# Cross-attention and FFN on eight cores: wk's first chunk moved ahead of x of batch 1, and the order at tiles 4 to 6 changed

## The chip, the cores and the metric

One Trainium2 chip, all 8 cores. Every core runs the same program on its own two of the 16 batches; nothing is exchanged between cores. The time is the device time of the slowest core, in microseconds (us). The profile shows one execution, on its slowest core unless another is named. TensorE has two clock levels, 2.4 GHz (granted clock 1.00) and 1.2 GHz (0.50).

## The reference

```python
def _L0_xattn_ref(x, attention_mask, k_cache, v_cache, Wq, bq, Wk, bk, Wv, bv):
    Q = jnp.einsum('bqe,fe->bqf', x, Wq) + bq
    K_new = jnp.einsum('bqe,fe->bqf', x, Wk) + bk
    V_new = jnp.einsum('bqe,fe->bqf', x, Wv) + bv
    ...  # K_new, V_new take the place of the cache's last 112 rows
    scores = jnp.einsum('bqe,bke->bqk', Q, K) * scale + attention_mask
    attn = jax.nn.softmax(scores, axis=-1)
    return jnp.einsum('bqk,bke->bqe', attn, V)

def _L0_ffn_ref(x1, w_up_q, w_up_scale, b_up, ...):
    w_up = dequant4bit(w_up_q, w_up_scale).T          # (q - 7.5) * scale
    y1 = x1 @ w_up + b_up + x1 @ w_up_lora_a @ w_up_lora_b
    x2 = jax.nn.relu(y1)
    w_down = dequant4bit(w_down_q, w_down_scale).T
    return x2 @ w_down + b_down + x2 @ w_down_lora_a @ w_down_lora_b

x = x + _L0_xattn_ref(_layernorm(x), mask, ctx, ctx, Wq, bq, Wk, bk, Wv, bv)
x = x + _L0_ffn_ref(_layernorm(x), w_up_q, ..., w_down_lora_b)
```

x is 16 x 112 x 512, the context 16 x 375 x 512, the hidden size of the FFN is 2048, the rank of the low-rank terms 16. All is float32.

## The kernel before

Each engine has its own instruction list, in the order in which the code is written; semaphores tie the lists together. Where float32 accuracy is wanted at the faster product rate, a matrix is split in a high part (ScalarE copies it with rounding: `wk_hi`, `w_hi`, hidT's first half) and a low part (VectorE subtracts: `wk_lo`, `w_lo`, hidT's second half), and three products stand for one.

**Start.** SyncE issues nearly all loads on one queue, in this order: x of batch 0, x of batch 1 (224 KB each), wk in four chunks of 256 KB, wq in two parts, cols, then k's context, masks, wv, v's context, scales and the quantised weights. VectorE takes the sums of x of batch 0, then of batch 1 (`ln_sums`, L495), then norms both (L505). TensorE meanwhile runs idle products on a matrix of zeros (`keep_clock`, L742), WARM[0] = 11 of them, transposes x of batch 0 (L750), runs WARM[1] = 1 idle product, transposes batch 1, runs WARM[2] = 1, and starts on k (`project`, L766, 48 products of 128x224, then 48 more for q). k needs x_hi of both batches (three of the four halves for the first products) and `wk0_hi`, the high part of wk's first chunk, which VectorE copies (L640) as soon as it has landed. v's context (L822 reads it) lands at about 28 us.

**FFN.** 16 tiles of 128 hidden units. For tile n, TensorE does `lora_down_a(n)` (L885, needs hid_lo of tile n), `down(n)` (L894, six products, needs w_lo of tile n), then `up(n + 3)` (from tile 7 on L867, needs w_lo of tile n + 3) and `lora_up(n + 3)` (L876; at tile 8 it needs the third quarter of lora_b_up, split by L386 and L620). ScalarE's list per tile is `hidden(n)` (L413, L414), then `weights_high` of a tile three ahead (L404, needs the dequantised weights). VectorE's is `hid_low(n)` (L613), `weights_low` (L607), and the dequantising of later tiles (`dequantise_down`, L600, two tiles at once; `dequantise_up`, L590). The order of these calls at each n is written out by hand.

Of the kernel before, what the change touches and what calls it, by code (L numbers as in the profile page):

```python
# [33 lines left out]
KT = E // P  # L34
H, R, BLOCK = 2048, 16, 64
HT = H // P
# [6 lines left out]
LORA_B_UP, LORA_B_DOWN = 0, H  # L43
# [2 lines left out]
COL_BQ, COL_BK, COL_BUP = 0, KT, 2 * KT  # L46
COLS = 2 * KT + HT
ZEROS = 512
WARM = (11, 1, 1, 2, 2)
NP = HT // 2  # L50
HID_SLOTS = 4
WHOLE = 7
# [7 lines left out]
def build(nc, x, mask, ctx_k, ctx_v, w_qkv, cols, rows, scale_up, scale_down, lora, q_up_down, out):  # L60
    with ExitStack() as ctx:
# [169 lines left out]
        def load_w(engine, stage, m, i, sems):  # L231

            first, end = W_PARTS[m][i]
            engine.dma_start(flat(stage[:, first:end, :]), w_qkv[m, :, first * E:end * E]).then_inc(sems[i], 16)

        @block.sync
        def _(sp):
            def load_kctx(b):
                sp.dma_start(k_raw[:, b, :, S:KPAD], ctx_k[b]).then_inc(s_kctx[b], 16)

            def load_mask(b):
                sp.dma_start(logits[0:S, b, 0:KEYS], mask[b]).then_inc(s_mask[b], 16)

            def load_vctx(b):
                sp.dma_start(v[:, b, 1:VT, :],
                             ctx_v[b, P - S:VROWS, :].rearrange("(p t) e -> p t e", t=VT - 1)).then_inc(s_vctx[b], 16)
                sp.dma_start(v[S:P, b, 0, :], ctx_v[b, 0:P - S, :]).then_inc(s_vctx[b], 16)

            def load_scale_up(i):
                part = slice(*SCALE_PARTS[i])  # L250
                sp.dma_start(scale_up_sb[:, part, :], scale_up[:, part, :]).then_inc(s_scale_up[i], 16)

            def load_lora(i):
                part = slice(i * LORA_PART, (i + 1) * LORA_PART)
                sp.dma_start(lora_raw[:, part], lora[:, part]).then_inc(s_lora[i], 16)

            def load_first_q(which, done):
                sp.dma_start(pairs[0][0][:, :, which, :],
                             q_up_down[0:2, :, which, :].rearrange("n p e -> p n e")).then_inc(done, 16)

            def load_q(i):
                if i == 3:
                    sp.wait_ge(kproj, KT)
                elif i == 4:
                    sp.wait_ge(scored, NB)
                elif i == 6:
                    sp.wait_ge(vproj, NB)
                elif i == 7:
                    sp.wait_ge(qproj, KT)
                sp.dma_start(pairs[i][0][:].rearrange("p n w e -> p n (w e)"),  # L270
                             q_up_down[2 * i:2 * i + 2].rearrange("n p w e -> p n (w e)")).then_inc(s_q[i], 16)

            for b in range(NB):
                sp.dma_start(x_in[0:S, b, :], x[b]).then_inc(s_x[b], 16)
            for i in range(KT):
                load_w(sp, wk_raw, 0, i, s_wk)
            for i in range(2):
                load_w(sp, wq_raw, 1, i, s_wq)
            sp.dma_start(cols_sb[:], cols).then_inc(s_cols, 16)
            load_kctx(0)  # L280
            load_mask(0)
            load_w(sp, wv_raw, 2, 0, s_wv)
            load_kctx(1)
            sp.dma_start(rows_sb[0:S, 0, :], rows[0].partition_broadcast(S)).then_inc(s_rows[0], 16)
            load_mask(1)
            load_vctx(0)
            load_vctx(1)
            load_scale_up(0)
            sp.dma_start(lora_raw[:, LORA_A_UP:LORA_COLS], lora[:, LORA_A_UP:LORA_COLS]).then_inc(s_lora_a, 16)
            load_first_q(0, s_q_up)  # L290
            sp.dma_start(scale_down_sb[:], scale_down).then_inc(s_scale_down, 16)
            load_first_q(1, s_q_down)
            load_lora(0)
            load_scale_up(1)
            load_q(1)
            load_q(2)
            load_lora(1)
            load_q(3)
            load_scale_up(2)
            load_q(4)  # L300
            load_lora(2)
            load_q(5)
            load_scale_up(3)
            load_lora(3)
            load_lora(4)
            load_q(6)
            sp.dma_start(rows_sb[0:S, 1, :], rows[1].partition_broadcast(S)).then_inc(s_rows[1], 16)
            load_q(7)
            sp.wait_ge(out_done, 1)
            sp.dma_start(out[0], y[0:S, 0, :]).then_inc(s_out, 16)  # L310
            sp.wait_ge(out_done, 2)
            sp.dma_start(out[1, :, 0:E // 2], y[0:S, 1, 0:E // 2]).then_inc(s_out, 16)
            sp.wait_ge(s_out, 48)
# [25 lines left out]
        def _(act):  # L339
# [43 lines left out]
            def b_up_high(i):  # L383
                act.wait_ge(s_lora[i], 16)
                part = slice(i * LORA_PART, (i + 1) * LORA_PART)
                act.activation(lora_b_up[:, part], lora_raw[:, LORA_B_UP + i * LORA_PART:LORA_B_UP + (i + 1) * LORA_PART],  # L386
                               ACT.Copy).then_inc(b_up_hi, 1)
# [73 lines left out]
            for n in range(HT):  # L461
                hidden(n)
                if n == 1:
                    act.wait_ge(z_copied, 2 * NB)
                    act.activation(flat(z_split[0][:]), flat(zT[:]), ACT.Copy).then_inc(z_hi, 1)
                elif n == 2:
                    weights_high(2)
                    weights_high(3)
                    b_up_high(1)
                elif n == 3:  # L470
                    weights_high(4)
                    weights_high(5)
                elif n == 4:
                    weights_high(6)
                    weights_high(7)
                elif n > 4 and n + 3 < HT:
                    weights_high(n + 3)
                if n == 4:
                    b_up_high(2)
                elif n == 8:  # L480
                    b_up_high(3)
                elif n == 9:
                    act.wait_ge(s_lora[4], 16)
                    act.activation(lora_b_down[:], lora_raw[:, LORA_B_DOWN:LORA_B_DOWN + E],
                                   ACT.Copy).then_inc(b_down_hi, 1)
# [7 lines left out]
        def _(dve):  # L493
# [122 lines left out]
            def b_low(tile, at, i, n, high, needed, done):  # L616

                dve.wait_ge(high, needed)
                part = tile[P // 2:P, i * n:(i + 1) * n]
                dve.tensor_tensor(part, lora_raw[P // 2:P, at + i * n:at + (i + 1) * n], raw(part),  # L620
                                  ALU.subtract).then_inc(done, 1)
# [61 lines left out]
            for n in range(HT):  # L683
                hid_low(n)
                if n == 0:
                    dequantise_up(3)
                elif n == 1:
                    dequantise_down(1)
                    dequantise_up(4)
                    weights_low(2)  # L690
                elif n == 2:
                    weights_low(3)
                    b_low(lora_b_up, LORA_B_UP, 1, LORA_PART, b_up_hi, 2, b_up_lo)
                    dequantise_down(2)
                    dequantise_up(5)
                    weights_low(4)
                elif n == 3:
                    dve.wait_ge(z_hi, 1)
                    dve.tensor_tensor(flat(z_split[1][:]), flat(zT[:]), raw(flat(z_split[0][:])),
                                      ALU.subtract).then_inc(z_lo, 1)  # L700
                    dequantise_down(3)
                    dequantise_up(6)
                    weights_low(5)
                    dequantise_up(7)
                elif n == 4:
                    weights_low(6)
                    weights_low(7)
                    b_low(lora_b_up, LORA_B_UP, 2, LORA_PART, b_up_hi, 3, b_up_lo)
                    dequantise_down(4)
                    dequantise_up(8)  # L710
                    dequantise_up(9)
                elif n + 3 < HT:
                    weights_low(n + 3)
                    if n % 2 == 0 and n + 4 < HT:
                        dequantise_down(n // 2 + 2)
                    if n + 5 < HT:
                        dequantise_up(n + 5)
                if n == 8:
                    b_low(lora_b_up, LORA_B_UP, 3, LORA_PART, b_up_hi, 4, b_up_lo)
                elif n in (13, 14):  # L720
                    add_bias(n - 13)
                elif n == 12:
                    b_low(lora_b_down, LORA_B_DOWN, 0, E, b_down_hi, 1, b_down_lo)
# [292 lines left out]
```

## Time and profile before

| | before |
|---|---|
| median of 2 runs | 100.14 us (99.84 to 100.44) |
| the profiled execution | 100.46 us |
| its span, slowest core (core 2) | 98.7 us |
| spans of the 8 cores | 96.5 to 98.7 us |
| TensorE busy | 90.6 us (92% of the span) |
| VectorE, ScalarE busy | 74.8 and 46.7 us |
| DMA | 18.32 MB, 186 GB/s over the span |

In the trace, a row of the order of time gives start, length, engine, line, operation, tiles and count; square brackets at its end give how long the engine sat idle before it, and for whom. The chain that ended last is read back from the last instruction. Matmul rows overlap, since they are pipelined: the distance of their starts is the pace.

### The profile page before, as it was taken

The page shows a single profiled execution, that of the slowest core. Times are in us where ns is not written, and L with a number is a line of the kernel's source. Part 1 is how long each engine was busy: PE and PEld are TensorE (multiplying, and loading weights), DVE is VectorE, ACT ScalarE, POOL GpSimd, SP SyncE. Part 2 cuts the span into 40 slices and gives each one's busy share as a digit, 9 for nine tenths or more (in the row PEclk, how much of TensorE's full clock was granted, in tenths as well). Part 3 has the DMA queues.
Part 4 walks back from the last instruction along what each step waited for, and adds up shares of the span by engine and source line. Part 5 has one row for each costly group of instructions (what it writes and reads, how often), then busy time and mean ns, then how long its engine had stood idle before and what let it go on. Part 6 is the DMA issues. An engine that isn't in the chain of part 4 may idle for free.

```text
span 98.7 us, 1472 instructions; the slowest of 8 cores (96.5 to 98.7 us)
## 1 busy us (share of the span) xinstructions
PE 90.6 (92%) x546; PEld 75.3 (76%) x547; DVE 74.8 (76%) x131; ACT 46.7 (47%) x94; POOL 3.5 (4%) x14
## 2 busy tenths in 40 slices
PE   5974999999999999999999999939999999999970
PEld 2342899998795667969998889838888998889750
DVE  0393995818973559699999999989899998981480
ACT  5014784619534016037982727176492947633200
POOL 4050000000000020200000000000000000000000
PEclk9999669999999999999999999999999999999999
DMA  1889999998899999999999998761000000000005
GB/s 34 208 218 292 331 350 336 288 184 215 202 204 317 315 230 297 357 296 274 243 276 350 315 214 296 309 229 55 0 0 0 0 0 7 0 0 0 0 5 181
DMA packets 7750, 18.32 MB, mean 186 GB/s; under 512 B 816, under 2 KB 2544, under 8 KB 7616
## 3 DMA queue, kind: packets, MB, share of 16 engines
q1 hardware_dynamic: 7616, 18.13, 62.8%
q10 hardware_dynamic: 128, 0.11, 0.4%
q8 instruction: 4, 0.07, 0.3%
q14 instruction: 2, 0.02, 0.1%
HBM read 17.78 MB, written 0.46 MB: 185 GB/s over the span
## 4 chain that ended last, share of the span: by engine, by line
PE 63%; DVE 18%; DMA 8%; ACT 5%; issue 2%; SPq 1%; ACTq 0%
PE ps L894 14%; PE ps L766 12%; PE ps L867 11%; DMA wk_raw<-in_w_qkv 8%; PE ps L801 6%; PE ps L822 6%; DVE w_real L600 5%; PE ps L787 5%; DVE w_lo L607 4%; ACT w_hi L404 4%; DVE w_real L590 3%; PE ps L885 2%; PE ps L840 2%; PE ps L848 2%; DVE hidT L613 2%
## 5 line engine op out<-in xcount | busy, mean ns | idle before, releaser
L894 PE MATMUL ps<-w_hi,hidT 128*112 128x512 f32 x60 | 21.2, 394 | 0.0
L404 ACT ACTIVATE w_hi<-w_real 128x1024 fp32r<-128x1024 f32 (+1 forms) x16 | 13.6, 869 | 14.4 <-DVE w_real L600 10.4
L607 DVE TENSOR_TENSOR w_lo<-w_real,w_hi 128x1024 fp32r<-128x1024 f32 (+1 forms) x16 | 15.7, 988 | 1.5 <-ACT w_hi L404 1.3
L867 PE MATMUL ps<-z_split,w_hi 128*128 128x224 f32 x72 | 12.5, 274 | 0.0
L894 PEld LDWEIGHTS ps<-w_hi,hidT 128*112 128x112 f32 x60 | 10.5, 174 | 2.5
L867 PEld LDWEIGHTS ps<-z_split,w_hi 128*128 128x128 f32 x72 | 11.5, 191 | 1.0 <-issue 0.2
L894 PE MATMUL ps<-w_lo,hidT 128*112 128x512 f32 x30 | 11.8, 393 | 0.0
L590 DVE SCALAR_TENSOR_TENSOR w_real<-q_raw,scale_up_sb 128x512 f32<-128x512 int32 x16 | 10.8, 685 | 0.0
L867 PE MATMUL ps<-z_split,w_lo 128*128 128x224 f32 x36 | 9.9, 274 | 0.0
L600 DVE SCALAR_TENSOR_TENSOR w_real<-q_raw,scale_down_sb 128x1024 f32<-128x1024 int32 x8 | 9.8, 1221 | 0.1
L413 ACT ACTIVATE hidT<-ps,cols_sb 128x224 fp32r<-128x224 f32 x16 | 7.1, 441 | 4.5 <-PE ps L876 4.5
L859 PE MATMUL ps<-zT,w_real 128*128 128x224 f32 x40 | 8.4, 352 | 0.0
L613 DVE TENSOR_TENSOR hidT<-hid_raw,hidT 128x224 fp32r<-128x224 f32 x16 | 6.2, 388 | 2.4 <-ACT hid_raw L414 2.3
L859 PEld LDWEIGHTS ps<-zT,w_real 128*128 128x128 f32 x40 | 7.5, 189 | 0.4
L742 PE MATMUL ps<-zeros 128*128 128x512 bf16 x16 | 6.6, 553 | 1.2 <-POOL zeros L318 1.1
L766 PE MATMUL ps<-xT,wk_hi 128*128 128x224 f32 x32 | 6.1, 330 | 1.6 <-DVE wk_hi L640 1.5
L885 PE MATMUL ps<-hidT,lora_a_down 128*32 128x224 f32 x32 | 5.8, 266 | 1.5 <-DVE hidT L613 1.5
L414 ACT ACTIVATE hid_raw<-ps,cols_sb 128x224 f32<-128x224 f32 x16 | 7.1, 445 | 0.0
L766 PEld LDWEIGHTS ps<-xT,wk_hi 128*128 128x128 f32 x32 | 5.4, 242 | 2.1 <-issue 2.1
L867 PEld LDWEIGHTS ps<-z_split,w_lo 128*128 128x128 f32 x36 | 6.9, 192 | 0.0
L894 PEld LDWEIGHTS ps<-w_lo,hidT 128*112 128x112 f32 x30 | 5.2, 175 | 0.9
L822 PE MATMUL ps<-v,pT 128*112 128x256 f32 (+1 forms) x18 | 5.9, 460 | 0.0
(96 smaller groups left out, 145.3 us busy)
## 6 DMA issues: line engine op xcount, KB each, us to landing
q_raw<-in_q_up_down SPq DMA_DIRECT2D x7, 1024.0 KB, 19.4
lora_raw<-in_lora SPq DMA_DIRECT2D x5, 256.0 KB, 19.1
k_raw<-in_ctx_k SPq DMA_DIRECT2D x2, 528.0 KB, 11.3
wk_raw<-in_w_qkv SPq DMA_DIRECT2D x4, 256.0 KB, 7.7
wq_raw<-in_w_qkv SPq DMA_DIRECT2D x2, 512.0 KB, 8.8
wv_raw<-in_w_qkv SPq DMA_DIRECT2D x1, 1024.0 KB, 11.3
v<-in_ctx_v SPq DMA_DIRECT2D x2, 512.0 KB, 12.3
q_raw<-in_q_up_down SPq DMA_DIRECT2D x2, 512.0 KB, 17.2
```

The lines of the kernel that those rows point to most:

```text
L404: act.activation(w_part(0, n, part), w_real(n)[:, part, :], ACT.Copy).then_inc(w_hi, 1)
L413: act.activation(hidT[0][:, slot, :], ps[:, HID[slot], 0:T], ACT.Relu, bias=bias)
L590: dve.scalar_tensor_tensor(w_real(n)[:, 0, :].rearrange("p (k h) -> p k h", k=KT), q_raw(n)[:, 0, :].rearrange("p (k h) -> p k h", k=KT), ...
L600: dve.scalar_tensor_tensor(real[:, :, 1, :], raw_tile[:, :, 1, :], -ZERO_POINT, scale_down_sb[:].unsqueeze(1).broadcast_to([P, 2, E]), ALU ...
L607: dve.tensor_tensor(w_part(1, n, part), w_real(n)[:, part, :], raw(w_part(0, n, part)), ALU.subtract).then_inc(w_lo, 1)
L613: dve.tensor_tensor(hidT[1][:, slot, :], hid_raw[:, slot, :], raw(hidT[0][:, slot, :]), ALU.subtract).then_inc(hid_lo, 1)
L766: mm = pe.matmul(ps[:, banks[f], 0:T], w[i][:, k, f * P:(f + 1) * P], xT[j][:, k, :], start=(k == 0 and (i, j) == PASSES[0]), stop=(k == K ...
L822: mm = pe.matmul(ps[0:S, AV[b][half], 0:E // (b + 1)], pT[:, b, t * S:(t + 1) * S], v[:, b, t, part], start=(i == 0), stop=(i == VT - 1))
L859: pe.matmul(ps[:, HID[n % HID_SLOTS], 0:T], w_real(n)[:, 0, k * P:(k + 1) * P], zT[:, k, :], start=(k == 0), stop=False)
L867: pe.matmul(ps[:, HID[n % HID_SLOTS], 0:T], w_part(a, n, 0)[:, k * P:(k + 1) * P], z_split[b][:, k, :], start=(k == 0 and (a, b) == PASSES ...
L885: mm = pe.matmul(ps[0:2 * R, LORA_V, 0:T], a_both, hidT[b][:, n % HID_SLOTS, :], start=(n == 0 and b == 0), stop=(n == HT - 1 and b == 1))
L894: mm = pe.matmul(ps[0:S, ACC[b], :], hidT[a][:, n % HID_SLOTS, rows_of(b)], w_part(c, n, 1), start=(n == 0 and (a, c) == PASSES[0]), stop= ...
```

## The change

Three edits. SyncE issues wk's first chunk between x of batch 0 and x of batch 1. The idle products in front of, between and behind the transposes of x become 14, 3 and 4. In the FFN, at tile 4 VectorE leaves out the third quarter of lora_b_up and the dequantising of up of tile 9, and does them at tile 5, together with the low part of tile 8; ScalarE's third quarter of lora_b_up moves from tile 4 to tile 5 too.

```diff
-WARM = (11, 1, 1, 2, 2)
+WARM = (14, 3, 4, 2, 2)
...
             for b in range(NB):
                 sp.dma_start(x_in[0:S, b, :], x[b]).then_inc(s_x[b], 16)
-            for i in range(KT):
+                if b == 0:
+                    load_w(sp, wk_raw, 0, 0, s_wk)
+            for i in range(1, KT):
                 load_w(sp, wk_raw, 0, i, s_wk)
...
                 elif n == 4:
                     weights_high(6)
                     weights_high(7)
-                elif n > 4 and n + 3 < HT:
+                elif n == 5:
+                    b_up_high(2)
+                    weights_high(8)
+                elif n > 5 and n + 3 < HT:
                     weights_high(n + 3)
-                if n == 4:
-                    b_up_high(2)
-                elif n == 8:
+                if n == 8:
                     b_up_high(3)
...
                 elif n == 4:
                     weights_low(6)
                     weights_low(7)
-                    b_low(lora_b_up, LORA_B_UP, 2, LORA_PART, b_up_hi, 3, b_up_lo)
                     dequantise_down(4)
                     dequantise_up(8)
+                elif n == 5:
+                    b_low(lora_b_up, LORA_B_UP, 2, LORA_PART, b_up_hi, 3, b_up_lo)
                     dequantise_up(9)
+                    weights_low(8)
+                    dequantise_up(10)
```

Lines below the first edit move by two to six in the changed kernel. SyncE's list at its start, before:

```order
L274 DMA x_in<-in_x 112x512 x2
L234 DMA wk_raw<-in_w_qkv 128x512 x4
L234 DMA wq_raw<-in_w_qkv 128x1024 x2
L279 DMA cols_sb<-in_cols 128x24
L239 DMA k_raw<-in_ctx_k 128x4x264
```

And now:

```order
L274 DMA x_in<-in_x 112x512
L234 DMA wk_raw<-in_w_qkv 128x512
L274 DMA x_in<-in_x 112x512
L234 DMA wk_raw<-in_w_qkv 128x512 x3
L234 DMA wq_raw<-in_w_qkv 128x1024 x2
L281 DMA cols_sb<-in_cols 128x24
L239 DMA k_raw<-in_ctx_k 128x4x264
```

x of batch 1 now stands behind one chunk of wk; what follows wk keeps its place.

VectorE from hid_low of tile 4 to hid_low of tile 6, before (w_real_114 is the weight buffer of tiles 8 and 9, w_lo_112 the low parts of tiles 6 and 7, w_lo_115 those of 8 and 9):

```order
L613 TENSOR_TENSOR hidT_88<-hid_raw,hidT_87 128x224
L607 TENSOR_TENSOR w_lo_112<-w_real_111,w_hi_131 128x512
L607 TENSOR_TENSOR w_lo_112<-w_real_111,w_hi_132 128x1024
L620 TENSOR_TENSOR lora_b_up<-lora_raw,lora_b_up 64x512
L600 SCALAR_TENSOR_TENSOR w_real_114<-q_raw_113,scale_down_sb 128x2x512
L590 SCALAR_TENSOR_TENSOR w_real_114<-q_raw_113,scale_up_sb 128x512 x2
L613 TENSOR_TENSOR hidT_88<-hid_raw,hidT_87 128x224
L607 TENSOR_TENSOR w_lo_115<-w_real_114,w_hi_125 128x1024
L590 SCALAR_TENSOR_TENSOR w_real_117<-q_raw_116,scale_up_sb 128x512
L613 TENSOR_TENSOR hidT_88<-hid_raw,hidT_87 128x224
```

And now:

```order
L616 TENSOR_TENSOR hidT_88<-hid_raw,hidT_87 128x224
L610 TENSOR_TENSOR w_lo_112<-w_real_111,w_hi_131 128x512
L610 TENSOR_TENSOR w_lo_112<-w_real_111,w_hi_132 128x1024
L603 SCALAR_TENSOR_TENSOR w_real_114<-q_raw_113,scale_down_sb 128x2x512
L593 SCALAR_TENSOR_TENSOR w_real_114<-q_raw_113,scale_up_sb 128x512
L616 TENSOR_TENSOR hidT_88<-hid_raw,hidT_87 128x224
L623 TENSOR_TENSOR lora_b_up<-lora_raw,lora_b_up 64x512
L593 SCALAR_TENSOR_TENSOR w_real_114<-q_raw_113,scale_up_sb 128x512
L610 TENSOR_TENSOR w_lo_115<-w_real_114,w_hi_125 128x1024
L593 SCALAR_TENSOR_TENSOR w_real_117<-q_raw_116,scale_up_sb 128x512
L616 TENSOR_TENSOR hidT_88<-hid_raw,hidT_87 128x224
```

The hid_low of tile 5, the second L616 row, now has two operations fewer ahead of it; lora_b_up and one L593 follow it, in front of w_lo of tile 8. TensorE's list changes only in the counts of idle products.

## Rows read from the trace of the kernel before

**Rows 1.** Spans of three cores: length, mean granted clock

```profile
core 1: 97.3 us, clock 1.000
core 2: 98.7 us, clock 0.983
core 3: 98.4 us, clock 1.000
```

**Rows 2.** Chain that ended last, core 2: start us, length us, what

```profile
2.11 7.59 DMA wk_raw<-in_w_qkv
...
66.12 1.39 PE ps L894 x6
```

**Rows 3.** Order of time, core 2, start: start us, length us, then the instruction

```profile
1.10 4.87 PE L742 MATMUL ps<-zeros 128*128 128x512 bf16 x11 [1.10 <-POOL zeros L318]
...
9.09 0.43 DVE L640 CAST wk_hi<-wk_raw 128x512 fp32r<-128x512 f32 x1 [1.58 <-DMA wk_raw<-in_w_qkv]
...
9.66 0.68 PE L766 MATMUL ps<-xT,wk_hi 128*128 128x224 f32 x4 [1.46 <-DVE wk_hi L640]
...
17.12 1.05 PE L766 MATMUL ps<-xT,wq_hi 128*128 128x224 f32 x8
```

**Rows 4.** Order of time, core 0, start

```profile
4.71 0.68 DVE L495 BATCH_NORM_STATS2 bn_raw<-x_in 112x6 f32<-112x512 f32 x1
...
6.27 0.65 PE L750 MATMUL ps<-ident,x_norm 112*128 112x112 f32 x4 [1.30 <-DVE x_norm L505]
...
7.03 0.74 PE L750 MATMUL ps<-ident,x_norm 112*128 112x112 f32 x4
...
7.89 0.70 PE L766 MATMUL ps<-xT,wk_hi 128*128 128x224 f32 x4
```

**Rows 5.** DMA issues (core 2, page): KB each, us to landing; last row wk, core 0

```profile
wk_raw<-in_w_qkv SPq DMA_DIRECT2D x4, 256.0 KB, 7.7
...
x_in<-in_x SPq DMA_DIRECT2D x2, 224.0 KB, 3.2
...
DMA to landing us min/median/max: 4.1/5.0/8.3
```

**Rows 6.** Stretches, cores 2 (three) and 0: length, PE busy, PEclk, DMA share, GB/s

```profile
0.00:3.50 3.50, 2.40 (x6) 1.00 0.38 122
3.50:5.25 1.75, 1.75 (x5) 1.00 0.76 135
0.00:9.10 9.10, 6.59 (x21) 1.00 0.69 180
...
3.50:5.25 1.75, 1.46 (x6) 1.00 0.91 290
```

**Rows 7.** Stretch of slow clock, core 2, same columns

```profile
10.50:13.50 3.00, 3.00 (x14) 0.51 1.00 354
```

**Rows 8.** Waits of TensorE, core 3: us in total, times, longest us

```profile
PE ps L822 <- DMA v<-in_ctx_v: 1.2, 1, 1.2
```

**Rows 9.** Order of time, core 2, VectorE and then TensorE at tiles 4 and 5

```profile
62.22 0.69 DVE L620 TENSOR_TENSOR lora_b_up<-lora_raw,lora_b_up 64x512 fp32r<-64x512 f32 x1
62.94 1.23 DVE L600 SCALAR_TENSOR_TENSOR w_real<-q_raw,scale_down_sb 128x1024 f32<-128x1024 int32 x1
64.08 1.29 DVE L590 SCALAR_TENSOR_TENSOR w_real<-q_raw,scale_up_sb 128x512 f32<-128x512 int32 x2
65.29 0.39 DVE L613 TENSOR_TENSOR hidT<-hid_raw,hidT 128x224 fp32r<-128x224 f32 x1
65.94 1.23 DVE L607 TENSOR_TENSOR w_lo<-w_real,w_hi 128x1024 fp32r<-128x1024 f32 x1 [0.27 <-ACT w_hi L404]
...
65.73 0.39 PE L885 MATMUL ps<-hidT,lora_a_down 128*32 128x224 f32 x2 [1.51 <-DVE hidT L613]
...
67.35 0.31 PE L867 MATMUL ps<-z_split,w_hi 128*128 128x224 f32 x1
```

**Rows 10.** Order of time, core 1, TensorE: first products of k and of q

```profile
9.34 0.68 PE L766 MATMUL ps<-xT,wk_hi 128*128 128x224 f32 x4 [1.27 <-DVE wk_hi L640]
...
15.15 1.06 PE L766 MATMUL ps<-xT,wq_hi 128*128 128x224 f32 x8
```

## The prediction

> **What bounds the kernel now.** I began with the spans of the cores [rows 1]: the time is that of the slowest core, 98.7 us in the profiled execution. That execution took 100.46 us, so 1.76 us lie around the span; the median of the runs shown, 100.14 us, is 0.3 us below it. Then the chain that ended last on core 2 [rows 2]. Until 9.7 us it is the transfer of wk. Much later, on VectorE from 62.2 us, it runs through lora_b_up, w_real twice and the hidT of tile 5, for which TensorE sat idle for 1.51 us [rows 9]. These are the two waits that the change can touch; most of the rest is TensorE's own work.
>
> The start differs from core to core, and this decides the forecast. On core 2 the products of k start at 9.66 us, after 1.46 us of waiting for wk_hi, which VectorE copies at 9.09, when wk's first chunk has landed [rows 3]. On core 0 they start at 7.89 and waited for x only [rows 4]. There the first chunk landed 4.1 us after its issue at 1.64, on core 2 about 7.4 us after (9.09 less 1.65; x takes 3.2 us, wk 7.7 by the median) [rows 5]. I looked at all eight: cores 1, 5 and 7 are like core 2, and 3, 4 and 6 like core 0. The stretches of DMA traffic show why: from 3.5 to 5.25 us core 2 moves 135 GB/s and core 0 290 [rows 6]. This stall begins when 0.43 MB have moved (122 GB/s for 3.5 us), so when x (2 x 224 KB) is nearly through and wk's first chunk (256 KB) is next. By 9.1 us core 2 has moved 1.64 MB (180 GB/s), more than x and all of wk, yet only the first chunk of wk has landed: a few of the 16 DMA engines lag behind the others, and a transfer lands with its last engine.
>
> The cores with an early wk gain little by it: core 3 waits 1.2 us for v later [rows 8] and ends at 98.4, 0.3 us before core 2. Core 2 lost something else. After its idle time the granted clock was 0.51 from 10.5 to 13.5 us, that is 1.2 GHz [rows 7], and k took 7.46 us (9.66 to 17.12, [rows 3]). On core 1, at 2.4 GHz throughout, it took 5.81 [rows 10]. The loss is 1.65 us.
>
> **Tiles 4 to 6.** Nothing is dropped. Ahead of hid_low of tile 5, VectorE no longer does lora_b_up (62.22 to 62.94, so 0.72 us) nor the second dequantise_up (half of 64.08 to 65.29, 0.60 us); both come behind it [rows 9]. So hid_low(5) starts at 62.22 + 1.14 + 0.60 = 63.96 and TensorE starts L885 of tile 5 at 64.4, not 65.73. On ScalarE b_up_high(2) moves behind hidden(5), which makes that earlier too. But the work is only put off: hid_low 0.33, lora_b_up 0.72, dequantise_up(9) 0.61 and w_lo of tile 8, 1.23, end at 66.85. TensorE is through with down of tile 5 at 66.0 (65.73 to 67.35 is 1.62 us) and then waits 0.85 us for that w_lo, which up(8) needs. Up(8) started at 67.35; it now starts at 66.93. So of 1.33 us at L885 there remain **0.42 us**; the stall goes to w_lo of tile 8. What is really won is the 0.27 us in which VectorE waited for ScalarE's w_hi(8), which now comes in time, and TensorE's lag behind it. That 0.27 is the lower bound, should hid_low of a later tile bind next; the upper is 0.5.
>
> **Idle products.** 11 became 14, 1 became 3, 1 became 4. The first 11 took 4.87 us on core 2 [rows 3], 14 end at about 7.3 at most, before a later x can be transposed. The others cost time if x is what k waits for: a 128x512 product takes 0.23 us at full clock (six in 1.39, [rows 2]). On core 0 VectorE started on batch 1 at 4.71, the transposes of batch 0 at 6.27 (+1.56), of batch 1 at 7.03 (+2.32), k at 7.89 (+0.86) [rows 4]. With three products between (1.56 + 0.48 for the transposes + 0.69) the second transposes start at +2.73, and with three more behind them k at 2.73 + 0.86 + 0.64 = 4.2 us after x of batch 1, where it was 3.2. What they give back: TensorE does not idle before k, so the clock stays up, and wk_hi and wk_lo get ahead, so that 48 products run at the full pace of about 5.4 us and not 5.8: 0.4 us.
>
> **Transfers.** wk's first chunk is issued one place earlier and x of batch 1 one later, with 256 KB more ahead of it. The three together are the same 704 KB and end when they ended. On core 0 that is 5.7 us (1.64 + 4.1), so k starts at 9.9 and not 7.89: 2.0 later, 1.6 with the 0.4 back. On those cores the later wait for v takes in most of it, since v's place in the queue is unchanged: 1.2 us on core 3, where k moves 1.8 - 0.4. Without that cover they would be 1.4 to 1.6 us slower. On the cores like 2 all hangs on what the stall does to x. If x gets through as on core 0, k starts near 10: core 2 ends at 98.7 + 0.4 - 1.65 - 0.4 - 0.4 = 96.6, core 1 at 97.3 + 0.7 - 0.8 = 97.2. The slowest is then core 3 with 98.4 - 0.42 + 0.2 = **98.2**; with 1.76 around it 99.95, and **99.6** by the lower level of the median.
>
> The Trainium skill has a rule that speaks against this order: DMA: Bandwidth & Descriptors, section on queues, rings and completion order, says that each DMA engine consumes a queue's descriptors in ring order. The trace agrees as far as it shows: x, wk and v land in the order of issue. By that rule x can't pass an engine that is stuck in wk's chunk, and the time is that of the rival that follows.
>
> **Rivals.** (1) *x is caught in the stall*: slower. Transfers land in the order in which they were issued. If the stall comes at 3.5 us again, or with wk's first chunk, x of batch 1 lies behind it and lands when that chunk lands now, 9.1 us on core 2. All waits then, since VectorE's order puts the norm of batch 0 behind the sums of batch 1. k starts 4.2 us later, at 13.3, that is 3.6 later than now; core 1 ends at 97.3 + 3.6 - 0.8 = 100.1 at full clock. But TensorE would idle from 7.3 to 10.7, longer than the 1.46 us after which core 2 fell to 1.2 GHz: 1.65 more on k and 7 x 0.22 = 1.5 on the idle products, 103.2. With 1.76 around them 101.8 to 105, value 103.3. It decides from x landing after about 6.5 us. For it: the order of landing, and four of eight cores with the stall. Against it: four cores carry the same 704 KB through by 4.5 us (0.43 MB, then 290 GB/s), the stall lies just where four chunks of wk press in behind x, and a first chunk that goes alone with x behind it may not meet it. One execution can't tell. (2) *A part of it*: x lands at 6.5 to 7.5 us on some cores, or the idle products lie on a path that v no longer covers; 1 to 2 us on a core like 1 or 3: 100.3 to 101.8. (3) *Better than forecast*: with the stall and the slow clock gone, v comes earlier too, core 3 loses its 1.2 us and all cores end at 96.4 or below: 97.9. (4) *The tiles give nothing*, as another hid_low ends last: 0.4 more, inside the ranges.
>
> **How the numbers follow.** As forecast 0.42 (its own range 99.0 to 100.3), rival 1 0.36, rival 2 0.14, rival 3 0.08. About 2% is what a measurement of this kernel can tell from no change, so 98.1 to 102.1. Faster is rival 3, 0.08; slower is rival 1 without its mild end, 0.32; the rest, 0.60, is the same. The range reaches into both sides: 98.4 leaves out most of rival 3, 103.6 the worst third of rival 1.
>
> **What would show it.** Right: in the new profile VectorE starts the sums of batch 1 before 6.5 us on all cores, the granted clock stays at 1.00 from 10 to 14 us, k starts near 10 us everywhere, L885 of tile 5 waits 0.1 to 0.3 us, and TensorE waits some 0.8 us ahead of up(8). Wrong: VectorE idle until 8 us for x, and TensorE idle for x_norm. Then rival 1 holds, and the tiles' 0.4 us can't be seen in the total.

## The result, and the profile after

The changed kernel takes 104.33 us (median of 11 runs, 103.76 to 105.22) against 101.22 us (10 runs, 99.84 to 102.01) for the kernel before on the same chips. The ratio is 1.0368, with a 95% interval of 1.0319 to 1.0416: **slower by 3.7%**, outside the range I gave. The profiled execution took 104.36 us. Here and below the medians count every run, and the ratios and intervals only the fast ones, since some executions of either kernel are some per cent longer with cores of a die at a lower clock; so a ratio is not the quotient of the two medians.

The head of the page:

```profile
span 102.6 us, 1489 instructions; the slowest of 8 cores (97.6 to 102.6 us)
PE 93.2 (91%) x555; PEld 76.1 (74%) x555; DVE 74.7 (73%) x131; ACT 46.5 (45%) x94; POOL 3.5 (3%) x14
```

Before, the cores lay between 96.5 and 98.7 us; now they lie between 97.6 and 102.6. VectorE and ScalarE are as busy as before, so the new time is idle time, a slower clock, or more idle products. Spans and mean granted clock of three cores, to be held against [rows 1]:

```profile
core 0: 101.6 us, clock 0.966
core 6: 97.6 us, clock 1.000
core 7: 102.6 us, clock 0.963
```

In this execution seven of eight cores have a mean clock of 0.96 to 0.98. Core 6 alone stayed at 1.00, and is the fastest. The chain that ended last, core 7, up to k and q, same columns as [rows 2]:

```profile
1.64 7.58 DMA x_in<-in_x
9.24 0.70 DVE bn_raw L498
...
10.81 0.98 PE ps L756 x4
11.79 1.28 PE ps L748 x3
13.07 0.75 PE ps L756 x4
13.81 1.71 PE ps L748 x4
15.52 11.26 PE ps L772 x96
```

The transfer that is waited for is no longer wk's but x of batch 1. Behind it on the chain stand 1.28 and 1.71 us of idle products (L748), which had been off the path. The start of core 7 in order of time, VectorE and then TensorE, which answers to [rows 3]:

```profile
3.48 0.69 DVE L498 BATCH_NORM_STATS2 bn_raw<-x_in 112x6 f32<-112x512 f32 x1 [3.48 <-DMA x_in<-in_x]
9.24 0.69 DVE L498 BATCH_NORM_STATS2 bn_raw<-x_in 112x6 f32<-112x512 f32 x1 [4.66 <-DMA x_in<-in_x]
...
10.81 0.98 PE L756 MATMUL ps<-ident,x_norm 112*128 112x112 f32 x4 [3.96 <-DVE x_norm L508]
...
14.96 2.44 PE L772 MATMUL ps<-xT,wk_hi 128*128 128x224 f32 x12
...
21.25 1.06 PE L772 MATMUL ps<-xT,wq_hi 128*128 128x224 f32 x8
```

x of batch 0 is summed at 3.48, as early as ever; the sums of batch 1 begin at 9.24, after VectorE has waited 4.66 us for them. TensorE then waits 3.96 us for x_norm, and k starts at 14.96 instead of 9.66 [rows 3]: 5.30 us later. k itself takes 6.29 us (14.96 to 21.25) where it took 7.46, so q starts 4.13 us later than on core 2 before. At the end of the span 3.9 of it are left (102.6 against 98.7).

On all cores the sums of batch 1 now begin late, in two groups: 6.88, 7.02, 7.55 and 7.62 us on cores 1, 6, 3 and 4; 8.71, 8.85, 9.24 and 9.45 on cores 5, 0, 7 and 2. Before it was 4.4 to 5.2 everywhere. The two groups take one core each of 0/1, 2/3, 4/5 and 6/7. The stretches show what goes with it. Columns as in [rows 6]; cores 7 (five rows), 1 (one) and 6 (one):

```profile
3.50:5.25 1.75, 1.75 (x5) 1.00 0.63 33
5.25:7.00 1.75, 1.59 (x5) 1.00 0.96 221
7.00:9.00 2.00, 0.00 (x0) 1.00 0.94 324
9.50:16.00 6.50, 5.19 (x19) 0.52 1.05 349
0.00:7.00 7.00, 5.74 (x14) 1.00 0.70 123
...
3.50:5.25 1.75, 1.75 (x6) 1.00 0.75 117
...
9.50:16.00 6.50, 6.50 (x55) 1.00 0.97 288
```

From 3.5 to 5.25 us core 7 receives 33 GB/s. Core 0 received 290 in that stretch before and core 2 135 [rows 6]. Of all eight cores now none gets above 138 GB/s there; before, four had 224 to 290. So the stall did not go away with the new order: the low rate is on every core, and x of batch 1 is still on its way. But the low rate is the smaller part of the delay. The 704 KB of x and the chunk are 0.72 MB, and by the fifth row core 7 has received 0.86 MB by 7.0 us (7.0 x 123 GB/s); at the rates of the rows 0.72 MB were reached at about 6.4 us, an estimate. x was complete only at 9.2. So later chunks came in while a part of x was out. The fourth row shows what the idle time brings: from 9.5 to 16 us core 7 is at 0.52, half clock, and core 6 at 1.00. Core 6 also waited for x_norm, 3.0 us, and did not fall.

Tiles 4 and 5, core 7, VectorE and then TensorE, the counterpart of [rows 9]:

```profile
67.99 0.39 DVE L616 TENSOR_TENSOR hidT<-hid_raw,hidT 128x224 fp32r<-128x224 f32 x1
68.41 0.69 DVE L623 TENSOR_TENSOR lora_b_up<-lora_raw,lora_b_up 64x512 fp32r<-64x512 f32 x1
69.74 1.22 DVE L610 TENSOR_TENSOR w_lo<-w_real,w_hi 128x1024 fp32r<-128x1024 f32 x1
...
68.43 0.39 PE L891 MATMUL ps<-hidT,lora_a_down 128*32 128x224 f32 x2
...
71.10 0.45 PE L873 MATMUL ps<-z_split,w_hi 128*128 128x224 f32 x2 [0.88 <-DVE w_lo L610]
```

L891 of tile 5 waits for nothing now, where it waited 1.51 us (0.1 to 0.3 was forecast); TensorE waits 0.88 us for w_lo of tile 8 instead. That is the move of the stall that was forecast (0.85). From the first product of lora_a_up to the end core 7 takes 59.4 us (102.6 less 43.23), where core 2 took 59.6 before (98.7 less 39.08). Over the eight cores it is 59.2 to 59.4 us now and was 59.6 to 60.2, the middle values 0.4 us apart: the FFN is faster by what was forecast, and the whole loss lies ahead of it. TensorE's wait for v, 1.2 to 2.0 us on cores 0, 3, 4 and 6 before, is gone on all cores, as the later k takes it in. Core 6, late by 2.5 us at k but at full clock, ends at 97.6 us, where it ended at 97.7.

### The profile page after: what moved, and what is told of

Its sections match the earlier page's. It is cut to its first block, busy times and chain, and to the rows that moved or that the text cites. A ratio compares the mean times of both kernels' runs of the same rounds, so it can differ in the third digit from the quotient of the medians.

```text
span 102.6 us, 1489 instructions; the slowest of 8 cores (97.6 to 102.6 us)
## 1 busy us (share of the span) xinstructions
PE 93.2 (91%) x555; PEld 76.1 (74%) x555; DVE 74.7 (73%) x131; ACT 46.5 (45%) x94; POOL 3.5 (3%) x14
## 4 chain that ended last, share of the span: by engine, by line
PE 63%; DVE 19%; DMA 7%; ACT 4%; issue 2%; SPq 1%; ACTq 0%
PE ps L900 12%; PE ps L772 11%; PE ps L873 11%; DMA x_in<-in_x 7%; PE ps L807 5%; PE ps L828 5%; DVE w_lo L610 5%; DVE w_real L603 5%; PE ps L793 4%; PE ps L748 4%; ACT w_hi L406 3%; DVE w_real L593 3%; PE ps L891 2%; PE ps L846 2%; PE ps L854 2%
## 5 line engine op out<-in xcount | busy, mean ns | idle before, releaser
L748 PE MATMUL ps<-zeros 128*128 128x512 bf16 x25 | 10.3, 574 | 1.1 <-POOL zeros L320 1.1
L593 DVE SCALAR_TENSOR_TENSOR w_real<-q_raw,scale_up_sb 128x512 f32<-128x512 int32 x16 | 10.9, 686 | 0.1
L616 DVE TENSOR_TENSOR hidT<-hid_raw,hidT 128x224 fp32r<-128x224 f32 x16 | 6.2, 388 | 2.4 <-ACT hid_raw L416 2.3
L748 PEld LDWEIGHTS ps<-zeros 128*128 128x128 bf16 x25 | 3.4, 140 | 5.3 <-issue 4.1
L498 DVE BATCH_NORM_STATS2 bn_raw<-x_in 112x6 f32<-112x512 f32 x2 | 1.4, 694 | 8.1 <-DMA x_in<-in_x 8.1
L344 ACT ACTIVATE xT<-ps 128x224 fp32r<-128x224 f32 x4 | 1.4, 358 | 10.8 <-PE ps L756 10.7
```

Source lines behind the costliest of these rows:

```text
L593: dve.scalar_tensor_tensor(w_real(n)[:, 0, :].rearrange("p (k h) -> p k h", k=KT), q_raw(n)[:, 0, :].rearrange("p (k h) -> p k h", k=KT), ...
L748: pe.matmul(ps[:, bank, :], zeros[:, 0:P // 2].bitcast(BF16), zeros[:].bitcast(BF16), start=True, stop=True)
```

## The experiments

Ratios are to the kernel before on the same chip, with 95% intervals. Batch 1's sums on VectorE are the mark for the landing of x.

### The three edits one by one

**The transfers alone**, on the kernel before:

```diff
                 sp.dma_start(x_in[0:S, b, :], x[b]).then_inc(s_x[b], 16)
-            for i in range(KT):
+                if b == 0:
+                    load_w(sp, wk_raw, 0, 0, s_wk)
+            for i in range(1, KT):
```

> Edit one alone: wk's first chunk between x of batch 0 and of batch 1; idle products and tiles as before. Theory Q (x of batch 1 waits behind the chunk, and everything waits for it): x of batch 1 lands at 7 to 9.5 us on most cores as in the full change; the seven idle products that lay on the path at half pace are only two here, 5 x 0.43 = 2.1 us less, and the 0.4 us of the tiles are missing: 1.5 to 2.5 us slower than the kernel before, ratio 1.015 to 1.025. Theory P (the idle products are the loss, the late x is covered by later waits for v): no more than 0.5 us slower, ratio under 1.005.

Measured: 103.56 us against 100.98, ratio 1.0312 (1.0228 to 1.0395). This one edit carries nearly the whole loss, more than the 1.015 to 1.025 that I had expected of it. The sums of batch 1 in order of time, core 2 and core 3:

```profile
9.37 0.69 DVE L497 BATCH_NORM_STATS2 bn_raw<-x_in 112x6 f32<-112x512 f32 x1 [4.76 <-DMA x_in<-in_x]
...
6.65 0.69 DVE L497 BATCH_NORM_STATS2 bn_raw<-x_in 112x6 f32<-112x512 f32 x1 [1.99 <-DMA x_in<-in_x]
```

Stretches of the same two cores:

```profile
3.50:5.25 1.75, 1.75 (x5) 1.00 1.10 46
...
3.50:5.25 1.75, 1.75 (x5) 1.00 0.82 112
```

The pattern of the changed kernel is there again: 8.84 to 9.74 us on cores 0, 2, 4, 6 and 7, 6.65 to 7.21 on 1, 3 and 5, and the five late cores are the five that get least in the stretch (35 to 69 GB/s, against 108 to 173). The price of the clock can be read here too: core 4 starts k at 12.64 us and stays at full clock, core 0 starts it at 12.81 and falls to half; they end at 100.3 and 101.3 us. Core 4 ended at 97.9 before: of its late x come some 2.4 us, and of the half clock 0.8 to 1 on top, by these three spans.

**The idle products alone:**

```diff
-WARM = (11, 1, 1, 2, 2)
+WARM = (14, 3, 4, 2, 2)
```

> Idle products 14, 3, 4 alone. Theory Q: x comes in time, TensorE waits for wk or later for v on most cores, so the products are mostly covered, and on the cores that waited for wk the clock stays at 2.4 GHz: between 1 us faster and 0.5 us slower, ratio 0.990 to 1.005. Theory P: 1.5 us slower or more, ratio 1.015 and above.

Measured: 100.13 us, ratio 0.9986 (0.9939 to 1.0033). With x early, the added products cost nothing that can be measured. k starts some 0.4 to 1.2 us later on the cores with an early wk (8.78 to 9.13, where it was 7.89 to 8.40), but there the wait for v is shorter in return: at most 0.9 us, against 1.2 to 2.0 before. And no core falls to half clock at k, where cores 2 and 5 did before. Core 4, which waits longest for wk_hi (1.1 us), stretch of k:

```profile
9.50:16.00 6.50, 6.03 (x52) 1.00 1.05 353
```

Core 2 stood at 0.74 in that stretch before. The products also fill a part of the wait (1.1 us at most, and 1.5 and 1.8 on cores 2 and 5 before).

**The order of the tiles alone** (the last two hunks of the change; a part of the second):

```diff
-                    b_low(lora_b_up, LORA_B_UP, 2, LORA_PART, b_up_hi, 3, b_up_lo)
                     dequantise_down(4)
                     dequantise_up(8)
+                elif n == 5:
+                    b_low(lora_b_up, LORA_B_UP, 2, LORA_PART, b_up_hi, 3, b_up_lo)
                     dequantise_up(9)
+                    weights_low(8)
+                    dequantise_up(10)
```

> The order at tiles 4 to 6 alone. Both theories: 0.42 us faster on every core (0.27 to 0.5), ratio 0.995 to 0.997; the wait of 1.5 us at L885-like products of tile 5 becomes one of 0.8 to 0.9 us ahead of up of tile 8. If another hid_low ends last, 0 to 0.27 us.

Measured: 100.21 us, ratio 0.9949 (0.9901 to 0.9997), some 0.5 us, with an interval from nothing to 1 us, where 0.42 was forecast. On every core TensorE's waits no longer name hidT; in its place stands

```profile
PE ps L871 <- DVE w_lo L608: 0.9, 1, 0.9
```

**The whole change without the transfers:**

```diff
-                if b == 0:
-                    load_w(sp, wk_raw, 0, 0, s_wk)
-            for i in range(1, KT):
+            for i in range(KT):
```

> The full change with SyncE's queue as before. Theory Q: all of the loss is gone: 0.4 to 1.4 us faster than the kernel before, ratio 0.986 to 0.996. Theory P: still 1 us or more slower, ratio 1.01 and above.

Measured: 99.61 us, ratio 0.9900 (0.9850 to 0.9949). With the old order of the queue the changed kernel goes from 1.037 to 0.990. What is left of the change is worth 1.0%, about the 0.5% of the tiles and the nothing of the idle products within their intervals.

**The whole change with the old idle products:**

```diff
-WARM = (14, 3, 4, 2, 2)
+WARM = (11, 1, 1, 2, 2)
```

> The full change with the idle products back at 11, 1, 1. Theory W (once x is late, the five products more lie on the path at 0.43 us each): 1 to 2 us faster than the full change, ratio 1.020 to 1.030 to the kernel before. Rival (the products only fill idle time): like the full change, 1.035 to 1.04.

Measured: 103.02 us, ratio 1.0219 (1.0099 to 1.0339). TensorE in order of time, core 5, where the sums of batch 1 begin at 9.28:

```profile
10.85 0.98 PE L756 MATMUL ps<-ident,x_norm 112*128 112x112 f32 x4 [4.89 <-DVE x_norm L508]
11.62 0.63 PE L748 MATMUL ps<-zeros 128*128 128x512 bf16 x1
12.05 0.95 PE L756 MATMUL ps<-ident,x_norm 112*128 112x112 f32 x4
12.79 0.63 PE L748 MATMUL ps<-zeros 128*128 128x512 bf16 x1
13.07 2.15 PE L772 MATMUL ps<-xT,wk_hi 128*128 128x224 f32 x8
```

From the sums to k it takes 3.79 us here; on core 7 of the changed kernel 5.72 (9.24 to 14.96). So the five added products that stand behind the wait are on the path, and cost 1.9 us there at the slow clock. The totals agree in size (1.037 against 1.022), though their intervals overlap. The products that were to keep the clock up came after the idle time, when it had fallen. Core 6 of the changed kernel, at full clock, ran the same products and took 3.75 us from the sums to k, no more than the 3.79 here: there they cost no time that can be seen, at the slow clock 1.9 us.

### What delays x: 256 KB ahead of it, or wk's chunk as such

wk lies in memory as 128 rows of 8 KB, one for each partition, and a chunk of 256 KB is a strip of 2 KB from each row. The kernels below tell its size, its layout and its queue apart.

**Other bytes ahead of x.** wk stays behind x, and the scales of down, also 256 KB, go between:

```diff
             for b in range(NB):
                 sp.dma_start(x_in[0:S, b, :], x[b]).then_inc(s_x[b], 16)
+                if b == 0:
+                    sp.dma_start(scale_down_sb[:], scale_down).then_inc(s_scale_down, 16)
...
-            sp.dma_start(scale_down_sb[:], scale_down).then_inc(s_scale_down, 16)
```

> The kernel before, with another 256 KB (the scales of down, rows of 2 KB that lie without gaps in HBM, needed only much later) sent between x of batch 0 and x of batch 1; wk stays behind both. It tells whether the stall comes at a place in the stream, whatever is sent there, or with wk. Theory S (any 256 KB ahead put x of batch 1 into the stall near 3.5 to 4 us): x of batch 1 lands at 6.6 to 9.7 us as in the run with the queue edit alone, and the time is 2 to 3% above the kernel before. Theory C (the stall is due to the reading of wk's chunks): x of batch 1 comes only 0.7 to 1.2 us later, at 5.3 to 6.3 us on all cores, and the time is within 1% of before.

Measured: 101.93 us against 100.65, ratio 1.0100 (1.0049 to 1.0150). Order of time, cores 2 and 3:

```profile
6.10 0.69 DVE L496 BATCH_NORM_STATS2 bn_raw<-x_in 112x6 f32<-112x512 f32 x1 [1.12 <-DMA x_in<-in_x]
...
7.35 0.69 DVE L496 BATCH_NORM_STATS2 bn_raw<-x_in 112x6 f32<-112x512 f32 x1 [2.40 <-DMA x_in<-in_x]
```

The sums begin at 5.41 to 7.35 us over the eight cores: 0.4 to 2.4 us later than on the same core before, but none at 9. Every core is then at 0.50 to 0.67 of the clock from 10 to 14 us. So 256 KB of other bytes ahead of x cost something, and wk's chunk costs more. I had set 2 to 3% for a stall that comes at a place in the stream, and x by 6.3 us for one that comes with wk; neither fits whole. The stretches favour wk. Core 0, 5.25 to 7 us:

```profile
5.25:7.00 1.75, 0.10 (x1) 1.00 0.82 91
```

From 3.5 to 5.25 us no core falls under 146 GB/s here; the low rate (87 to 103 GB/s, on cores 0, 2, 5 and 7) comes only when 0.70 to 0.74 MB have moved, so when wk is next.

**wk's chunks contiguous in memory**, first with the new order of the queue:

```diff
+            if m == 0:
+                engine.dma_start(stage[:, first, :], wk_chunks[i]).then_inc(sems[i], 16)
+                return
...
+                if b == 0:
+                    load_w(sp, wk_raw, 0, 0, s_wk)
+            for i in range(1, KT):
...
+    wk_chunks = w_qkv[0].reshape(P, KT, E).transpose(1, 0, 2)
```

> The queue edit alone, but wk's four chunks lie each without gaps in HBM (now a chunk is 128 rows of 2 KB, 8 KB apart). Theory S: no change against the queue edit alone, 2.5 to 3.5% above the kernel before, x of batch 1 at 6.6 to 9.7 us. Theory C, in the form that the spacing of the rows makes the stall: x of batch 1 by 6 us on all cores, time within 1% of before.

Measured: 101.59 us, ratio 1.0107 (1.0065 to 1.0150). The same bytes in the same place of the queue; the sums begin at 6.54 to 7.47 on all eight cores, and the group at 9 us is gone. That is between the two expectations (no change, or x by 6 us). The latest of them, core 1, order of time:

```profile
7.47 0.69 DVE L500 BATCH_NORM_STATS2 bn_raw<-x_in 112x6 f32<-112x512 f32 x1 [2.56 <-DMA x_in<-in_x]
```

and its stretches:

```profile
0.00:3.50 3.50, 2.40 (x6) 1.00 0.40 108
3.50:5.25 1.75, 1.75 (x5) 1.00 1.11 217
0.00:7.00 7.00, 4.87 (x11) 1.00 0.72 182
```

By 5.25 us 0.76 MB have moved (3.5 x 108 + 1.75 x 217), more than the 0.72 MB of x and the chunk together, and by 7.0 us 1.27 MB (7.0 x 182); yet x is complete only at about 7.4. So much of the later chunks had arrived while a part of x was still out.

**Contiguous chunks in the old order**: the same without the second hunk.

> The kernel before with wk's four chunks each without gaps in HBM, order of the queue unchanged. Theory S: wk's first chunk lands at 8.3 to 9.4 us on four of eight cores as before, ratio 0.997 to 1.003. Theory C (spacing): it lands by 6.5 us on all cores, and 0 to 1% faster.

Measured: 99.37 us, ratio 0.9876 (0.9814 to 0.9939). wk's landing after its issue on core 7 (before: 6.7, 6.9, 7.1):

```profile
DMA to landing us min/median/max: 5.6/5.8/6.3
```

The two kinds of start are gone. The cast of wk0 stands at 7.32 to 7.71 on all eight cores (before 7.2 to 9.1), on most of them as early as VectorE's own list lets it, 2.5 us behind the sums of batch 1; for example on core 6

```profile
7.61 0.43 DVE L643 CAST wk_hi<-wk_raw 128x512 fp32r<-128x512 f32 x1
```

and no core falls to half clock at k. The number and size of the packets are as before (core 2; before, all but the rate is the same):

```profile
DMA packets 7750, 18.32 MB, mean 191 GB/s; under 512 B 816, under 2 KB 2544, under 8 KB 7616
```

So it is where the bytes lie that differs, not how they are cut. The chunks are now a tensor of their own too, and no run tells the spacing of the rows from the new place in memory; "the strips" stands for both below. What the layout lifts is the later stretch: from 7 to 9 us all cores now receive 183 to 265 GB/s. From 3.5 to 5.25 us the low rate is still there, 77 to 157 on cores 0 to 4, for example on core 1

```profile
3.50:5.25 1.75, 1.75 (x5) 1.00 0.75 77
```

and wk0 has landed by 7.6 us all the same. So that first low stretch is not the doing of the strips alone.

This kernel is also the fair base for the contiguous chunks in the new order: 1.0107 against 0.9876, so the order costs 2.3% even where wk is not read in strips. With strips it costs 3.1%. The two lie within each other's intervals, so that the strips make the order worse is shown by x (no core at 9 us), and not by the total.

**Contiguous chunks under the whole change**, to see whether the pieces add up:

> The full change with wk's chunks without gaps. With spacing out of the way only the 256 KB ahead of x of batch 1 and the idle products are left: x of batch 1 at 6.5 to 7.5 us on all cores, none at 8.5 or later; ratio 1.01 to 1.02. If the spacing has no part in the late x of the full change: 1.035 to 1.04 and x at 8.7 to 9.5 us on four cores.

Its diff is the change and the first and last hunk shown for the contiguous chunks. Its five runs took 101.51, 102.72, 111.11, 111.60 and 111.62 us, against 101.0 for the kernel before, so it gives no ratio. The profile is clear about x: 6.47 to 7.87 us, the latest on core 0, order of time:

```profile
7.87 0.69 DVE L501 BATCH_NORM_STATS2 bn_raw<-x_in 112x6 f32<-112x512 f32 x1 [2.77 <-DMA x_in<-in_x]
```

**wk's chunk on ScalarE's queue**, issued there at 0.74 us, together with x of batch 0 and ahead of x of batch 1, but not in its queue:

```diff
-            for i in range(KT):
+            for i in range(1, KT):
                 load_w(sp, wk_raw, 0, i, s_wk)
...
+            load_w(act, wk_raw, 0, 0, s_wk)
```

> The kernel before, with wk's first chunk issued by ScalarE's own queue at its start instead of SyncE's; x of both batches and the other chunks stay on SyncE's. Theory S: the engines alternate between the queues, so x and the chunk share the time; x of batch 1 lands about 0.5 to 1 us later than before or, where the stall catches it, at 7 us or more: 0 to 2.5% slower. Rival: an engine that is stuck holds up only its own queue's transfer, x lands by 5.5 us and the chunk by 7 us: 0.5 to 1% faster than before.

Measured: 103.56 us, ratio 1.0310 (1.0241 to 1.0378), as bad as in SyncE's queue and worse than the 2.5% at most that I had expected. Core 7, order of time, the sums of both batches:

```profile
6.98 0.69 DVE L496 BATCH_NORM_STATS2 bn_raw<-x_in 112x6 f32<-112x512 f32 x1 [6.98 <-DMA x_in<-in_x]
8.99 0.69 DVE L496 BATCH_NORM_STATS2 bn_raw<-x_in 112x6 f32<-112x512 f32 x1 [0.91 <-DMA x_in<-in_x]
```

Now even x of batch 0 is late, its sums at 5.08 to 6.98 us where they were at 3.4 to 4.2, and those of batch 1 begin at 6.56 to 8.99. A second queue is no second path. The Trainium skill says so (DMA: Bandwidth & Descriptors, section "Issuing engines are not separate DMA queues": transfers of all issuing engines run on the same 16 DMA engines and interleave), and the trace agrees, by 1.7 to 2.8 us on x of batch 0. So x need not stand behind the chunk in the same queue to be held up; a chunk issued at the same time on another queue is enough.

### The version that beats both

If reading wk in strips costs, so may wq (two parts, 4 KB of each 8 KB row). On top of the contiguous chunks of wk and of the new order of the tiles, with queue and idle products as before:

```diff
+            if m == 1:
+                engine.dma_start(flat(stage[:, first:end, :]), wq_parts[i]).then_inc(sems[i], 16)
+                return
...
+    wq_parts = w_qkv[1].reshape(P, 2, 2 * E).transpose(1, 0, 2)
```

> The kernel before with wk's chunks without gaps and the new order at tiles 4 to 6; queue order and idle products as before. If the two gains measured alone (1.2% and 0.5%) lie in different stretches of one path, they add: ratio 0.980 to 0.986, 98.6 to 99.3 us. Rival: what wk no longer holds up, v's arrival does, and the tiles' gain is all that is seen beyond the chunks': no less than 0.986.

> As the run with gapless wk and the new tile order, and wq's two parts without gaps too (now 128 rows of 4 KB, 8 KB apart). Theory D (the spacing of the rows slows the reading as such): wk's last chunk and wq land 0.3 to 1 us earlier, and k, q or v waits shrink by as much: ratio 0.975 to 0.982. Rival: rows of 4 KB already cover half of each step and read at full speed: no difference from the run without this edit, within 0.3%.

The first is without wq's parts, the second with them. Measured: 99.52 us, ratio 0.9882 (0.9804 to 0.9960), and **98.24 us, ratio 0.9758 (0.9683 to 0.9833)**, the fastest kernel of this study, 2.4% below the kernel before (1.7 to 3.2%) and, by the two ratios, 6% below the changed one (0.9758 / 1.0368). The tiles' order adds nothing that can be seen to the contiguous chunks (0.9882 against 0.9876 with intervals of 0.7% each way), where I had expected 0.986 at most. wq's layout is worth some 1.3% by the two ratios, whose intervals overlap a little; the rates bear it out. With both, core 1 moves from 7 to 9 us

```profile
7.00:9.00 2.00, 1.78 (x12) 1.00 1.25 329
```

and all eight cores 282 to 342 GB/s, where it was 99 to 324 before and 183 to 265 with wk alone. Before, core 6 had in this stretch

```profile
7.00:9.00 2.00, 2.00 (x13) 1.00 1.01 99
```

that is, its 16 DMA engines were busy all the time (1.01) and moved less than a third of what they move now: this low rate is one of slow transfers, not of an empty queue. All spans lie within 1.1 us (95.0 to 96.1), the longest being

```profile
core 1: 96.1 us, clock 1.000
```

The Trainium skill knows a cost of this kind: DMA: Bandwidth & Descriptors, section on latency and other measured facts, tells of lower rates where the rows of a tile lie megabytes apart in memory, and advises to pad the rows or to lay tiles out contiguously. Here the rows are only 8 KB apart; the advice holds, with 1.2% for wk and some 1.3% more for wq. That the cause is the same is not shown by any run.

## Why the prediction was wrong

**The step that failed** is the one under the transfers: "The three together are the same 704 KB and end when they ended", and with it "if x gets through as on core 0", from which 99.6 followed. I took the landing on the best core (wk's chunk 4.1 us after its issue, at 5.7 us) as the time by which these 704 KB are there, whatever their order and layout. The sums of batch 1 were to begin before 6.5 us on all cores and began at 6.9 to 9.45. Two things were wrong in it:

- A transfer is through when its last part has landed, and mine was a sum of bytes. I had read that very thing out of [rows 6] (1.64 MB moved on core 2 by 9.1 us, one chunk landed) and did not apply it to x. Now core 7 had received as many bytes as the three hold at about 6.4 us, and x was complete at 9.2: of the 3.5 us that it is behind my 5.7, some 2.8 are of this kind and 0.7 of the low rate, both estimates from its rows. Other bytes in the chunk's place still gave 5.4 to 7.35, and contiguous wk 6.5 to 7.5, with 0.76 MB moved at 5.25.
- wk's chunk brings its stall along. I argued that "the stall lies just where four chunks of wk press in behind x, and a first chunk that goes alone with x behind it may not meet it". It met it on all eight cores: 33 to 138 GB/s from 3.5 to 5.25 us. The four cores that I counted as free of it were those that had a low rate later: from 7 to 9 us they moved only 99 to 155 GB/s before, the others 287 to 324. That stretch of the same trace already said that no core is free of it, and only its time differs. Other bytes or contiguous wk in the chunk's place left 139 to 289 GB/s from 3.5 to 5.25 us, so the strips have a part in how low it is there.

**Rival 1 is what happened**, and nearly in its size: 103.3 given, 104.33 measured. Its terms on core 7: x at 9.1, its sums measured at 9.24; k 4.2 us later and 1.5 for idle products at half clock, so 14.8, measured 14.96; the fall of the clock after the idle time, as [rows 7] had shown it, seen on seven cores. Its 1.65 us on k was too much: k took 6.29 us, against 5.81 at full clock [rows 10], since it began so late that the clock was back early in it (0.50 from 16 to 16.5 us, 0.96 from 16.5 to 17). Against that its sum gave core 1 the 3.6 us of core 2; k started at 9.34 on core 1 [rows 10], so 13.3 is 4.0 later, and the sum 0.4 short. What it missed is that the other four cores were late too, by some 2 us, as rival 2 had it.

**The other steps.** The tiles: 0.42 us, measured 0.5% alone and 0.4 us of the FFN's time, the stall at L885 gone and 0.88 us at w_lo where 0.85 was forecast. That was right. So was the cover by v: no core waits for v any more, and core 6, which kept its clock, lost nothing. The idle products: nothing where x is early (0.9986), as the forecast's own case had it, and on the path where x is late, as rival 1 had it. "With the stall and the slow clock gone" did not come true: the clock stayed up in the kernels with x of batch 1 early and the new idle products, or with contiguous chunks in the old order of the queue, but not in this one.

**The chances.** For rival 1 I had the order of landing and four of eight cores with the stall; against it only an argument on what might not meet it. With rival 1 at 0.36 and its counterpart at 0.42, the range ended at 103.6, "the worst third" cut off; the time fell just there. An argument with no row behind it should not have outweighed a row.

What stays open: why one core of each neighbouring pair has the stall first, why the rate is low from 3.5 to 5.25 us even with contiguous chunks, and by what mechanism strips are slower. That the cores of a pair share something is an inference from the pattern; no run here separates it.

## What to carry to other kernels

A transfer moved to the front delays what it passes by more than its bytes: look at when each transfer's last part lands on all cores, and in more than one stretch, before a free core is taken as the rule. Ask first how the bytes lie in memory; changing the layout of a weight on the host's side gave what neither order of the queue did. And idle products are of use ahead of the wait that they are to bridge; behind it they are on the path, and where the clock has fallen they run at half speed.

## What the runs showed that I had not expected

- Strips of 2 KB out of 8 KB rows are read slowly at the start, on all eight cores at once: a core has a stretch at 33 to 155 GB/s at 3.5 us or at 7 us. With wk contiguous the rate from 7 to 9 us is at least 183 (0.9876 of the time before), with wq too (4 KB strips) at least 282 (0.9758, together with the tiles' order); a low rate from 3.5 to 5.25 us stays on some cores.
- The stall comes first on one core of each pair 0/1, 2/3, 4/5, 6/7, and which one changes from kernel to kernel (before: 1, 2, 5 and 7; with the new idle products alone: 0, 3, 4 and 7). In the kernel with the transfers alone, cores 6 and 7 both had it early.
- The chunk of 256 KB on another engine's queue holds up x of batch 0 by 1.7 to 2.8 us (the earliest and the latest core, against those before), though both were issued at the same time (0.74 us).
- The length of TensorE's wait does not alone decide the fall of the clock: core 6 waited 3.0 us for x_norm and stayed at 1.00 throughout, and with the transfers alone core 4 waited 4.4 and stayed at 1.00 from 9.5 to 16 us, while core 3 of the changed kernel waited 2.1 and core 2 of the kernel before 1.46 and fell to half.
